# One-hot matrices from digit products, and node maxima from bf16 parts of the logits, in a graph attention layer

**Profile.** How to read it: one execution, slowest core, us unless ns; L and a number is a source line. 1 busy time by engine, 2 the same in 40 slices (tenths; PEclk the granted TensorE clock), 3 DMA queues, 4 the chain that set the end, 5 groups by cost and what they waited for, 6 DMA issues and landing times. The chain is left out here.

```text
span 8513.4 us, 252747 instructions
## 1 busy us (share of the span) xinstructions
PE 7106.9 (83%) x47420; PEld 5388.9 (63%) x47421; DVE 5537.1 (65%) x14001; ACT 4490.4 (53%) x7058; POOL 4634.9 (54%) x4729
## 2 busy tenths in 40 slices
PE   1788888888648888888894799999999979998885
PEld 1455555566435555555663677777777768888774
DVE  5666676777656666776776466666666666665555
ACT  3444555555334455555552466666667765555452
POOL 0777777777427777777772477777666630000000
PEclk9999999999869999999997666666666655555555
DMA  4555555555225555555552577777766655544442
GB/s 156 135 134 134 134 134 134 133 134 135 75 61 134 134 134 134 135 134 134 135 135 51 146 207 208 208 210 203 194 177 179 170 132 165 159 147 143 135 133 70
DMA packets 986419, 1222.58 MB, mean 144 GB/s; under 512 B 302171, under 2 KB 630054, under 8 KB 984874
## 3 DMA queue, kind: packets, MB, share of 16 engines
q1 hardware_dynamic: 760558, 707.74, 29.3%
q0 software_dynamic: 225792, 514.10, 23.8%
HBM read 1079.77 MB, written 141.49 MB: 143 GB/s over the span
## 5 line engine op out<-in xcount | busy, mean ns | idle before, releaser
L776 POOL DMA_INDIRECT conv_rows<-src_table,conv_idx x3136 | 3111.6, 992 | 955.3 <-issue 907.7
L1195 POOL DMA_INDIRECT lg_rows<-kv_table,lg_idx x1568 | 1482.1, 945 | 777.6 <-issue 525.8
L696 PEld LDWEIGHTS ps<-conv_vals,conv_hot 128*128 128x128 f32 x7024 | 917.5, 192 | 504.7 <-issue 349.3
L696 PE MATMUL ps<-sm_vals,sm_hot 128*128 128x136 f32 x3512 | 956.2, 454 | 137.3 <-DVE acc L682 76.2
L840 ACT ACTIVATE conv_sq<-ps 128x512 f32<-128x512 f32 x784 | 468.1, 597 | 1111.3 <-PE ps L806 1015.5
L879 DVE TENSOR_REDUCE conv_var<-conv_sq 128x32 f32<-128x512 f32 x784 | 536.7, 685 | 772.6 <-ACT conv_sq L840 752.5
L696 PE MATMUL ps<-conv_vals,conv_hot 128*128 128x129 f32 x7024 | 939.3, 276 | 109.0 <-DVE acc L682 106.7
L800 PE MATMUL ps<-conv_rows,ident_b 128*128 128x512 bf16 x2352 | 646.4, 384 | 447.2 <-DMA conv_rows<-src_table,conv_idx 413.1
L696 PEld LDWEIGHTS ps<-sm_vals,sm_hot 128*128 128x128 f32 x3512 | 817.1, 330 | 200.9 <-DVE acc L682 113.2
L601 ACT ACTIVATE conv_pick<-conv_apart,one_col 128x512 f32 x878 | 633.8, 722 | 462.9 <-PE ps L616 315.1
L1253 ACT ACTIVATE acc<-ps,neg_win 128x512 f32<-128x512 f32 x976 | 622.6, 684 | 482.9 <-issue 195.4
(11 more groups left out here) (209 smaller groups left out, 11110.8 us busy)
## 6 DMA issues: line engine op xcount, KB each, us to landing
conv_dst<-dst_rows SPq DMA_DIRECT2D x784, 256.0 KB
acc<-dst_rows SPq DMA_DIRECT2D x392, 256.0 KB
v_edges<-lg_rows SPq DMA_DIRECT2D x392, 256.0 KB
sm_dst<-dst_rows SPq DMA_DIRECT2D x392, 256.0 KB, 3.3
sm_v<-v_edges SPq DMA_DIRECT2D x392, 256.0 KB, 2.6
conv_rows<-src_table,conv_idx POOLq DMA_INDIRECT x3136
conv_ea<-ea_parts SPq DMA_DIRECT2D x784, 36.0 KB
lg_rows<-kv_table,lg_idx POOLq DMA_INDIRECT x1568
```

What stands on the lines that cost most here:

```text
L696: last = pe.matmul(bank(SUMS[g])[:, 0:self.width], self.hot[g][:, j, :], vals[:, j, 0:self.width], start=(j == 0), stop=(j == TILES - 1))
L776: pool.indirect_dma_start(rows[r][:, j, :], None, src_table, bass.IndirectOffsetOnAxis(idx[r][:, j:j + 1], 0)).then_inc(S["rows_in"][r], 16)
L1195: pool.indirect_dma_start(rows[r][:, j, :], None, kv_table, bass.IndirectOffsetOnAxis(idx[r][:, j:j + 1], 0)).then_inc(S["rows_in"][r], 16)
```

**Starting point.**

| | us |
|---|---|
| median of 3 runs (8502.21 to 8527.25) | 8505.29 |
| the profiled execution | 8515.23 |
| its span | 8513.4 |

**Computes.**

```python
# x: (6250, 128); src, dst: (200000,); edge_attr: (200000, 4)
h = relu(layernorm(x))
def mesh_conv(x, w1, b1, g, bt, w2, b2):
    m = concat([x[dst], x[src], edge_attr]) @ w1 + b1
    m = silu(group_norm(m, g, bt)) @ w2 + b2
    return segment_sum(m, dst) / clip(count(dst), 1.0)
h1 = silu(group_norm(mesh_conv(h, ...))) + (silu(t_emb) @ tm_w + tm_b)
h2 = silu(group_norm(mesh_conv(h1, ...))) + h
q, k, v = (h2 @ w + b for w, b in ((qw, qb), (kw, kb), (vw, vb)))   # (n, 8, 16)
logits = (q[dst] * k[src]).sum(-1) * 16 ** -0.5 + (edge_attr @ ew + eb)
amax = segment_max(logits, dst)
pe = exp(logits - amax[dst])
w = pe / clip(segment_sum(pe, dst)[dst], 1e-6)
o = segment_sum(w[:, :, None] * v[src], dst) @ ow + ob
out = x + h2 + group_norm(o)
```

**Change tried.** Set-up makes, for each edge and each node, eight bf16 rows whose product over the eight is zero minus the squared distances of three digits (node block, window, place) plus one, times PEN on the node side. One product with 8 rows (K=8) then gives the distance of 512 edges to the 128 nodes of a block, and one Relu on ScalarE makes the one-hot matrix from PSUM; this goes for the picks of both passes and for the one-hot matrix of the sums. In the logits pass each window gets three bf16 products of 512 columns: two with the penalties of window and place, one that spreads the three bf16 parts of the logits, turned to lie by head; VectorE takes the maximum straight from PSUM, and windows are taken one by one, not in couples. The edge bias becomes a bf16 product of K=44. The broadcast destination rows are no longer loaded in these passes. `next_pair_of` works out on TensorE's registers which pair comes next, so that its distance is made ahead.

```diff
+DIGITS = 8
+ONE = 5
+DIGIT_OF_ROW = (0, 1, 2, ONE, ONE, 3, 4, ONE)
+BIAS_ROWS = (3, 4, 7)
 assert CHUNKS * CHUNK == BLOCKS and TAB_P * 4 == SUPERS
...
-    with eng.bass.Fori(tail + 1, ITERS, engines=(eng.engine,), head_slot={eng.engine: 0}) as i:
+    with eng.Fori(tail + 1, ITERS) as i:
...
+                    done(dve.tensor_scalar(node_b[:, 0, :], node_b[:, 0, :], blk, None, ALU.mult))
+                    done(dve.tensor_scalar(node_b[:, 1:3, :], node_f[:, 0:2, :], 2 * PEN, None, ALU.mult))
+                    done(dve.tensor_scalar(node_b[:, 3, :], node_f[:, 3, :], -P * PEN, None, ALU.mult))
+                    done(dve.tensor_scalar(node_b[:, 4, :], node_f[:, 2, :], -PEN, None, ALU.mult))
+                    done(dve.memset(node_b[:, 5, :], -P * PEN))
+                    done(dve.memset(node_b[:, 6, :], -PEN))
+                    done(dve.memset(node_b[:, 7, :], PEN))
+                    dve.sem_inc(nodes_made, 1)
...
+                    low, square = digit_i[:, 0, :], digit_i[:, 1, :]
+                    done(dve.tensor_scalar(square, rows_i[:, :], 7, None, ALU.arith_shift_right))
+                    done(dve.tensor_copy(digit_b[:, 0, :], square))
...
+                    done(dve.tensor_tensor(square, square, low, ALU.add))
+                    done(dve.tensor_scalar(low, square, 7, None, ALU.arith_shift_right))
+                    done(dve.tensor_copy(digit_b[:, 3, :], low))
+                    done(dve.tensor_scalar(low, square, P - 1, None, ALU.bitwise_and))
+                    done(dve.tensor_copy(digit_b[:, 4, :], low))
+                    done(dve.memset(digit_b[:, ONE, :], 1.0))
+                    assert count[0] == DIGITED
...
+        def pick_distance(pe, to, digits, slot, blk):
+            return pe.matmul(to, row_at(node_digits, blk), row_at(digits[0:DIGITS], slot), start=True, stop=True)
+        def hot_distance(pe, to, digits, slot, blk):
+            for j in range(TILES):
+                last = pe.matmul(to[:, j * P:(j + 1) * P], digits[0:DIGITS, bass.ds(slot, 1), j * P:(j + 1) * P].rearrange("p a e -> p (a e)"),
+                                 row_at(node_digits, blk), start=True, stop=True)
+            return last
...
+                idx, rows = deep("idx", [P, TILES], I32), deep("rows", [P, TILES, 2 * D])
+                edge = b("edge", [DIGITS + 9 * ED, DEPTH, SUPER], BF16)
+                digits = deep("digits", [DIGITS, SUPER], BF16)
+                zeros, place_of = b("zeros", [DIGITS, SUPER], BF16), b("place_of", [5, HEADS, WIN], BF16)
...
-                lg, lg_wide = b2("lg", [P, TILES * HEADS]), b2("lg_wide", [P, TILES, P])
-                top, w_ea = b("top", [P, 2]), b("w_ea", [ED + 1, HEADS])
...
+                        pick_distance(pe, bank(DIST), edge, 0, first).then_inc(S["dist"], 1)
...
+                                    blk_next, slot = next_pair_of(pe, regs, blk, end, coming[0] if coming else 0, r)
+                                    hold(pe, picks.made, q, S["pe_paced"])
+                                    pick_distance(pe, bank(DIST), edge, slot, blk_next).then_inc(S["dist"], 1)
+                                    for j in range(TILES):
+                                        for part in parts_of_dst(blk):
+                                            names = picks.buffers[:, half, j * P:(j + 1) * P].rearrange("p a e -> p (a e)")
+                                            last = pe.matmul(query[:, j * P:(j + 1) * P], names, part, start=False, stop=False, skip_group_check=True)
+                                    last.then_inc(picks.used, 1)
+                                    next_pair(pe, *picked)
+                                pairs(pe, (first, end), pair)
...
-                                pe.matmul(bank(QUERY[r % 2]), digit_w[:, :], zeros[:, :], start=True, stop=False, skip_group_check=True)
-                                pick_pe(pe, picks, picked, near, bank(QUERY[r % 2]).rearrange("p (j c) -> p j c", c=D), parts_of_dst)
...
                                 for j in range(TILES):
-                                    last = pe.matmul(bank(EDGE[r % 2])[:, j * HEADS:(j + 1) * HEADS], ea[r][:, j * P:(j + 1) * P], w_ea[:, :],
-                                                     start=(j == 0), stop=(j == TILES - 1), skip_group_check=True)
+                                    last = pe.matmul(bank(EDGE[r % 2])[:, j * HEADS:(j + 1) * HEADS], edge[:, r, j * P:(j + 1) * P], w_bias[:, :],
+                                                     start=True, stop=True)
...
+                                for j in range(TILES):
+                                    last = pe.matmul(bank(TURNED)[0:3 * HEADS, j * P:(j + 1) * P], parts[r][:, j, :, :].rearrange("p k h -> p (k h)"), ident_b[:, :],
+                                                     start=True, stop=True)
...
-                                pe.matmul(bank(AGAIN[r % 2]), digit_w[:, :], digits[r][:, :], start=True, stop=True).then_inc(S["dst_again"], 1)
-                                pe.wait_ge(S["wide"], s + 1)
-                                wait(pe, S["topped"], s - 1)
-                                for j in range(TILES):
-                                    last = pe.matmul(bank(WIDE[r % 2])[:, j * P:(j + 1) * P], lg_wide[r % 2][:, j, :], ident[:, :],
-                                                     start=(j == 0), stop=(j == TILES - 1), skip_group_check=True)
-                                last.then_inc(S["spread"], 1)
-                        slots(pe, SPREAD, body)
+                                pe.wait_ge(S["by_head"], s + 1)
+                                def window(w):
+                                    q = value(pe, seen[0], 1, WINDOWS * SUPERS)
+                                    to = ps[:, bass.ds(value(pe, seen[1], 0, 1) + SPREAD, 1), :].rearrange("p a e -> p (a e)")
+                                    of_window = node_digits[0:7, :, :].rearrange("k b n -> k (b n)")[:, bass.ds(w * WIN, 1)].to_broadcast([7, P])
+                                    pe.wait_ge(S["top"], q)
+                                    pe.matmul(to, of_window, digits[r][0:7, :], start=True, stop=False, skip_group_check=True)
+                                    pe.matmul(to, place_of[:, :, :].rearrange("k h n -> k (h n)"), digits[r][0:5, :],
+                                              start=False, stop=False, skip_group_check=True)
+                                    pe.matmul(to, head_of[:, :], by_head[r % 2][:, :], start=False, stop=True, skip_group_check=True).then_inc(S["spread"], 1)
+                                    next_pair(pe, *seen)
+                                pairs(pe, win_ends, window)
+                        slots(pe, TOP, body)
...
-                                    act.reg_add(seen, seen, 1)
-                                pairs(act, win_ends, couple, 2)
-                            if stage(WIDEN):
-                                s, r, k = stage(WIDEN)
-                                act.wait_ge(S["logits"], s + 1)
-                                wait(act, S["spread"], s - 1)
-                                act.activation(lg_wide[r % 2][:, :, :].rearrange("p j (h n) -> p (j h) n", n=WIN),
-                                               lg[r % 2][:, :].unsqueeze(2).to_broadcast([P, TILES * HEADS, WIN]), ACT.Copy).then_inc(S["wide"], 1)
...
+                                act.wait_ge(S["turned"], s + 1)
+                                wait(act, S["topped"], s - 1)
+                                act.activation(by_head[r % 2][:, :], bank(TURNED)[0:3 * HEADS, :], ACT.Copy).then_inc(S["by_head"], 1)
+                            if stage(LOGIT):
+                                s, r, k = stage(LOGIT)
+                                wait(act, S["turned"], s - (DEPTH - 1))
+                                hold(act, S["logits"], s + 1, S["act_paced"])
+                                act.activation(parts[r][:, :, 0, :], logits[:, bass.ds(s, 1), :].rearrange("p a (j h) -> p (a j) h", h=HEADS),
+                                               ACT.Copy).then_inc(S["first_part"], 1)
...
+                                    act.wait_ge(S["dist"], q)
+                                    hold(act, picks.used, q, S["act_paced"])
+                                    act.activation(picks.buffer(act, picked[1]), bank(DIST), ACT.Relu, scale=1.0 / PEN).then_inc(picks.made, 1)
+                                    next_pair(act, *picked)
...
+                                dve.wait_ge(S["first_part"], s3 + 1)
+                                dve.tensor_tensor(rest[r3 % 2][:, :, :], logits[:, bass.ds(s3, 1), :].rearrange("p a (j h) -> p (a j) h", h=HEADS),
+                                                  parts[r3][:, :, 0, :], ALU.subtract).then_inc(S["rest"], 1)
...
+                                dve.scalar_tensor_tensor(logits[:, bass.ds(s, 1), :].rearrange("p a c -> p (a c)"), dots[:, :], HD ** -0.5,
```

(139 more changed lines are left out.)

308 lines of the change are left out of this document (186 added, 122 removed).

**Estimate beforehand.** The prediction took TensorE to bound both passes, with GpSimd's gathers as the logits pass's floor; 8505 us less 260 (logits) less 60 (softmax) plus 40 (set-up) made 8225 us, range 7930 to 8560.

**Outcome.** Run time went up by 30.0%.

The changed kernel takes 11066.5 us (median, 11060.6 to 11071.9) against 8508.8 us before: a ratio of 1.3004, 95% interval 1.299 to 1.3018. The forecast was 8225 us.

The account below looks back on a forecast made before the run.

Parts of the forecast that it names:

- TensorE sets both passes: Logits and softmax passes: TensorE, 92 to 97% busy, sets the pace, with GpSimd's gathers behind it.
- product times: Logits pass: 2.6 us windows, 1.5 picks, 0.5 distances, 1.1 rest per batch; softmax pass: sums 2.5, two distances 1.0.
- the sum: Whole kernel: 8505 us, less 260 in the logits pass, less 60 in the softmax pass, plus 40 in set-up: 8225.
- the full clock: Logits pass: dense bf16 products should get clock 1.00, as in the convolution, for 3.5 us of TensorE per batch.
- counter-case: Both passes: clock stays 0.5 as products fill 5 to 24 rows; +120 and +176 us, about 8840; slower had chance 0.20.
- The floor of the gathers: Logits pass: GpSimd's gathers limit it to 5.1 us per batch against a mean of 5.75, nearly 260 us saved.
- The saved work: Logits pass: the f32 spread products and the window passes of ScalarE and VectorE go; no separate size given.

**Why the prediction was wrong.**

The kernel got 30% slower (11066.5 us against 8508.8) because in the changed kernel TensorE's sequencer, the part that runs its register, semaphore and branch instructions, sets the pace of the logits pass and the softmax pass, and not its array. The change puts two and a half times as many such instructions on it: 53 per batch in the logits pass, where there were 21, and 58 per batch in the softmax pass, where there were 23. It starts one every 0.14 us, almost without a pause: in the changed softmax pass the gaps over 0.5 us between two starts come to 76 of 3122 us. Shown by taking away only the register work that finds the next pair: with every product left in place the kernel took 9724.0 us, 1343 us less. With that work made four times over it took 13123.1 us. With 271 us of array time added to the softmax pass it took 11066.2 us, no more than without.

- **"TensorE sets both passes" was right in the engine and, where it mattered, wrong in the part of it.** The forecast took the array's busy share (92 to 97%) for its limit and summed product times. In the old logits pass that was so: the array was 95% busy, and the sequencer's gaps over 0.5 us came to 1140 of 2178 us. In the old softmax pass the sequencer was nearly full beside an array 89% busy: such gaps came to 144 of 1421 us, and the kernel before with one more span read per batch, nearly five sequencer instructions and no product more, was slower by a factor of 1.032. The sequencer does not stand in the busy rows. In one batch of the changed softmax pass the array waited 2.61 us on "issue" between two products, behind such instructions. The Trainium skill, page "Advanced Engine Details and Errata", section "Sequencer Loop", says that the sequencer executes control instructions itself, while engine instructions are pushed into a queue. The trace agrees: the array works on while the sequencer runs register instructions, and stands still, as in these 2.61 us, when the sequencer comes late to the next product.
- **No term of the sum was the register work.** This is the step that failed. The new kernel has `next_pair_of`, ten register calls, twice per pair in the softmax pass and once in the logits pass, and also a second kept span, more `hold` calls and register addresses for the distances. The forecast put all of it at nothing. `next_pair_of` alone measured 1.02 us per call, 1317 calls. The softmax pass was put at 3.4 to 4.1 us per batch and took 3122/392 = 7.96 us; the logits pass was put at 5.1 and took 7.58.
- **The clock went the other way.** The forecast gave the logits pass the full clock, since the convolution had 1.00 with dense bf16 products. It fell from 0.64 to 0.50 and stayed there, also in the run without the next-pair work, where the array was 96% busy. So the gaps between products are not what kept it low there. That the new products fill only 5 to 24 rows, as the counter-case of the forecast had it, fits, but no run changed the rows alone: this stays open. What the clock cost was not measured either. In that run the logits pass took 2511 us against 2178 before, 333 us more, but its sequencer was as full as its array, with an instruction every 142 ns. The other 462 us of the 795 are the next-pair work.
- **A faster array would have gained little here.** The Trainium skill, page "Advanced Engine Details and Errata", section "Clock Domains", has TensorE's sequencer at 1.2 GHz whatever the array does. The trace agrees: in the kernel before, the load of a span lasted 302 ns and the fused instruction at the head of the inner loop 103 ns in the convolution, at a granted clock of 1.00, and 302 and 104 ns in the softmax pass, at 0.50.
- **The floor of the gathers (5.1 us per batch) was never reached.** A gather still lasted 945 ns, but waited for the batches: the pass took 7.58 us per batch.
- **The product times were near, and partly by luck.** The counter-case had the logits pass at 6.05 us per batch at the low clock, and the array was busy 2447/392 = 6.24 us; but the forecast's own 3.5 us at the full clock make 7.0 at half of it, so 6.05 does not follow from its terms. In the softmax pass the f32 sums took 2.4 us where 2.5 had been put, the two distances took 1.4 us where 1.0 had been put, and the array was busy 1750/392 = 4.5 us against 4.1. There were 781 windows, 2 per batch. Set-up took 53 us more where 40 had been put.
- **The saved work was not on the path.** ScalarE's busy time fell from 1452 to 626 us in the logits pass, and the DMA share from 0.72 to 0.40, with no gain.
- **The forecast's counter-case (8840 us) named the clock alone** and fell short by 2227 us. With 7.0 us per batch in the logits pass it would have been about 9210 us (8505 + 392 x 1.25 + 176 + 40), still 1860 us short: the sequencer had no place in it.

With the softmax pass of before put back whole, the kernel took 9374.7 us and that pass 1422 us, so all of its 1701 us lie in the new pass. Of its parts only the next-pair work was tried alone, and it is 891 us. For the 810 us left there are the counts: without that work the pass still has 15187 sequencer instructions where there were 8933, at 147 ns each, with 176 us in gaps over 0.5 us. By these counts most of the 810 us goes to the second span, the added semaphore instructions and the register addresses; no run took these away one by one.

**What to carry to other kernels.**

Before an inner loop over short runs of work gets register arithmetic, kept loop ends or one more wait, count the sequencer's instructions per turn and set the times from start to start that these traces show, about 0.1 us for a plain one, 0.15 us for a semaphore, 0.1 to 0.3 us for a fused one and 0.36 us for a load, against the time of the turn. A busy share of 90% in the array does not say that the sequencer has room. Idle time that ends on "issue" ahead of products is a sign, and a run of sequencer instructions without long gaps from start to start is a better one: the wait list can name an engine that had long been done. The test is cheap: add or take away register work and leave the products. Work taken off ScalarE and VectorE brought nothing here while TensorE's sequencer was full.

**What the runs showed of the hardware.**

- A fused register instruction of TensorE's sequencer lasted 38 to 245 ns (medians of single lines), by what was fused in it: the one at the head of the inner loop went from 104 ns before to 245 ns with the next-pair work, and to 80 ns without it. A load of one word into registers lasted 303 ns.
- The sequencer's instructions lasted the same at either level of the array's clock: a load of a span 302 ns at a granted clock of 1.00 (convolution) and 302 ns at 0.50 (softmax pass before).
- 271 us more of array time in the changed softmax pass cost nothing, and 274 us less in the changed logits pass shortened it by 27 us: the array and its sequencer overlap almost wholly.
- At the low clock a product of 512 bf16 columns with 7 or 8 rows lasted 600 ns, and the granted clock stayed at 0.50 through a pass in which the array was 96% busy with bf16 products.
